# Gram product of a cross-attention kernel: three rows of three blocks and one block alone, with the diagonal of every row taken by symmetry

## The diff under test

Rows 0, 1 and 3 of S now have three blocks each (own, and two others), and row 2 has its own block alone. One tile Z holds, for each chunk, the four high blocks, a repeat of block 0, low blocks and doubled low blocks in 12 slots, arranged so that each row's operands are one strided slice. A chunk takes three high products of 390 columns, one product of 260 columns for block (2,2), which has high and low beside each other, three low products of 260 and three of 384 columns; before, it took 388, 390, 260, 260 high, 258, 260, 260, 260 low and 384, 384, 256, 256 by low. ScalarE repeats block 0 and doubles low block 0 of each chunk (VectorE does the doubling for chunk 0). The low part of block (2,2)'s column sum is added up on GpSimd and enters by one product of 2 columns. All four diagonal blocks are now added to their transposes, two and two, so two more blocks are turned. The fp32 block of chunk 0, computed before the rounded parts were there, is gone, and there is one warm-up product more. Among the copies and splits, x's second to fourth blocks move in front of those of S's rows, g's weights and x's fifth block in front of the sum of phi; T's rows are taken in the order 1, 0, 2, 3; a quarter of theta's second part goes ahead of T; and M takes T's last block last for both halves.

```diff
-    WARM_UP = 6
+    WARM_UP = 7
...
-    WHOLE_LAST = [0]
-    S_BLOCKS = [slice(0, 3), slice(1, 4), slice(2, 4), slice(0, 4, 3)]
...
+    HIGH_SLOTS, SLOTS = CB + 1, 2 * CB + 4
+    WIDE_ROWS = [0, 1, 3]
+    ROW_SLOTS = {0: slice(0, 3), 1: slice(1, 4), 3: slice(2, 5)}
+    LOW_SLOT = [6, 9, 8, 11]
+    LOW_ROW = {0: slice(10, 7, -1), 1: slice(5, 12, 3), 3: slice(8, 5, -1)}
+    OWN_PAIR = slice(2, 9, 6)
+    PAIR_TO_DOUBLE, PAIR_DOUBLED = slice(9, 12, 2), slice(5, 8, 2)
+    SLOT_TO_DOUBLE, SLOT_DOUBLED = 6, 10
+
+    OFF_SLOTS = {0: slice(1, 3), 1: slice(2, 4), 3: slice(2, 5, 2)}
+    OFF_AT = {0: slice(1, 3), 1: slice(1, 3), 3: slice(0, 3, 2)}
+    OFF_IN_S = {0: slice(1, 3), 1: slice(CB + 2, CB + 4), 3: slice(3 * CB + 2, 3 * CB - 1, -2)}
+    ZSUM_AT = {0: 1, 1: 1, 2: 0, 3: 0}
+    FILL_ORDER = [0, 2, 1, 3]
+    OFF_BLOCKS = {0: (1, 2), 1: (2, 3), 2: (), 3: (2, 0)}
...
-    T_ORDER = [1, 2, 0, 3]
-    T_BLOCKS = {1: [0, 1, 2, 3], 2: [0, 1, 2, 3], 0: [0, 1, 2, 3], 3: [1, 2, 0, 3]}
+    PAIR_NEEDS_ROWS = [1, 2, 3]
+
+    T_ORDER = [1, 0, 2, 3]
+    T_BLOCKS = {1: [0, 1, 2, 3], 0: [1, 2, 0, 3], 2: [0, 1, 3, 2], 3: [1, 2, 0, 3]}
...
-    T_BANK = {1: 0, 2: 1, 0: 2, 3: 3}
-    THETA_BANK = [7, 4, 5, 6]
+    T_BANK = {1: 0, 0: 6, 2: 1, 3: 3}
+    THETA_BANK = [7, 2, 5, 6]
...
+            def add_low(n):
+                before = Z[:, 0, LOW_SLOT[2], 0:P].bitcast(f32) if n == 1 else low_sum[:, :]
+                to = low_sum_r if n == NB - 1 else low_sum
+                if n > 1:
+                    pool.wait_ge(low_summed, n - 1)
+                nc.gpsimd.tensor_tensor(to[:, :], before, Z[:, n, LOW_SLOT[2], 0:P].bitcast(f32),
+                                        ALU.add)._wait_ge(z_split, n + 1).then_inc(low_summed, 1)
+
+            for n in range(1, NB):
+                add_low(n)
...
+            def repeat_z(n):
+                nc.scalar.copy(Z[:, n, CB, 0:P], z_blocks(n)[:, 0, :])._wait_ge(z_loaded[n], 16).then_inc(z_repeated, 1)
+
+            def double_zero(n):
+                nc.scalar.mul(Z[:, n, SLOT_DOUBLED, 0:P], Z[:, n, SLOT_TO_DOUBLE, 0:P].bitcast(f32),
...
             round_first_z()
-            for n in range(1, 5):
+            repeat_z(0)
+            for n in range(1, 4):
                 round_z(n)
+                repeat_z(n)
+                double_zero(n)
+            round_z(4)
+            repeat_z(4)
             root_variance()
-            round_z(5)
-            round_z(6)
-            round_z(7)
+            for n in range(5, 8):
+                round_z(n)
+                repeat_z(n)
+                double_zero(n - 1)
+            double_zero(7)
             round_weights(THETA_W)
             round_x(0)
+            round_x(1)
             keep_s(0)
             round_s(0)
-            round_x(1)
+            double_own()
             round_x(2)
             keep_s(1)
+            round_mirror(0)
+            round_s(1)
             round_x(3)
-            keep_s(2)
-            round_mirror(0)
+            keep_s(3)
+            round_mirror(1)
             round_phi(0)
-            round_mirror(1)
-            keep_s(3)
-            round_diagonal()
+            round_diagonal(0)
             round_phi(1)
-            round_s(1)
-            round_s(2)
+            round_s(3)
             round_mirror(2)
-            round_theta(0)
-            round_s(3)
             round_weights(G_W)
             round_x(4)
-            for n in range(3):
-                round_t(n)
+            round_diagonal(1)
+            round_t(0)
+            round_x(5)
+            round_theta(0)
+            round_t(1)
+            round_x(6)
+            round_t(2)
             round_phi_sum()
-            round_x(5)
+            round_x(7)
+            round_t(3)
             shift_x(0)
...
+            def double_first_zero():
+                nc.vector.tensor_scalar(Z[:, 0, SLOT_DOUBLED, 0:P], Z[:, 0, SLOT_TO_DOUBLE, 0:P].bitcast(f32), 2.0, None,
+                                        ALU.mult)._wait_ge(z_split, 1).then_inc(z_first_doubled, 1)
...
+            def keep_own():
+                nc.vector.tensor_tensor(S_full[:, KEPT_OWN, :], s_bank(2)[:, 0, 0:P], S_full[:, OWN_DOUBLED, :],
+                                        ALU.add)._wait_ge(own_doubled, 1).then_inc(own_kept, 1)
...
+            double_first_zero()
+            for n in range(1, 4):
+                split_z(n)
+                double_z(n)
             scales(1)
             scales(2)
-            split_z(4)
-            scales(3)
-            double_z(4)
-            scales(4)
-            split_z(5)
-            scales(5)
-            double_z(5)
-            split_z(6)
-            split_z(7)
-            double_z(6)
-            double_z(7)
-            scales(6)
-            scales(7)
+            for n in range(4, NB):
+                split_z(n)
+                double_z(n)
+            for step in range(3, 8):
+                scales(step)
             split_weights(THETA_W)
             split_x(0)
-            scales(8)
+            split_x(1)
             read_zsum(0)
             split_s(0)
-            for n in range(1, 4):
-                split_x(n)
+            keep_own()
+            read_zsum(2)
+            split_x(2)
             split_mirror(0)
-            add_diagonal()
+            read_zsum(1)
+            split_s(1)
+            add_diagonal(0)
+            split_x(3)
+            split_mirror(1)
             split_phi(0)
-            split_mirror(1)
-            split_diagonal()
+            split_diagonal(0)
             split_phi(1)
-            split_s(1)
-            read_zsum(1)
+            read_zsum(3)
+            split_s(3)
+            add_diagonal(1)
             split_mirror(2)
-            split_s(2)
-            read_zsum(2)
-            scales(9)
-            read_zsum(3)
+            split_diagonal(1)
             whole_t(0)
             sum_phi(0)
-            split_s(3)
             sum_phi(1)
+            split_t(0)
             whole_t(1)
+            split_weights(G_W)
+            split_t(1)
+            whole_t(2)
             sum_phi(2)
-            whole_t(2)
             sum_phi(3)
-            scales(10)
-            split_t(0)
-            split_t(1)
+            scales(8)
+            split_t(2)
+            split_x(4)
             whole_t(3)
             split_phi_sum()
-            split_weights(G_W)
-            split_x(4)
-            split_t(2)
+            scales(9)
             split_t(3)
             split_x(5)
+            scales(10)
             split_x(6)
+            split_x(7)
             whole_m(0)
-            split_x(7)
             split_weights(W_W)
+            whole_m(1)
             split_m(0)
-            whole_m(1)
...
-            def gram_whole(i):
-
-                last = S_BLOCKS[i].stop - 1
-                nc.tensor.matmul(s_bank(i)[:, s_bank(i).shape[1] - 1, 0:P], ZT[:, 0, i * P:(i + 1) * P],
-                                 ZT[:, 0, last * P:(last + 1) * P], start=True, stop=False)
...
             def gram_high(n, i):
-                moving, dst = row_parts(n, i, S_BLOCKS[i], slice(0, s_bank(i).shape[1]))
-                nc.tensor.matmul(dst, Z_high[:, n, i, 0:P], moving, start=(n == 0 and i not in WHOLE_LAST), stop=False)
+                nc.tensor.matmul(s_bank(i), Z[:, n, i, 0:P], Z[:, n, ROW_SLOTS[i], :], start=(n == 0), stop=False)
+
+            def gram_own(n):
+                nc.tensor.matmul(s_bank(2), Z[:, n, 2, 0:P], Z[:, n, OWN_PAIR, :], start=(n == 0), stop=False)
 
             def gram_low(n, i):
-                moving, dst = row_parts(n, i, THIRD_PASS[i], THIRD_AT[i])
-                nc.tensor.matmul(dst, Z_low[:, n, LOW_AT[i], :], moving, start=False, stop=False)
+                nc.tensor.matmul(s_bank(i)[:, OFF_AT[i], :], Z[:, n, LOW_SLOT[i], 0:P], Z[:, n, OFF_SLOTS[i], :],
+                                 start=False, stop=False)
 
             def gram_by_low(n, i):
-                lows, made = LOW_OF_ROW[i], whole_made(n, i)
-                if made:
-                    lows = slice(lows.start, lows.stop - 1, lows.step)
-                mm = nc.tensor.matmul(s_bank(i)[:, 0:s_bank(i).shape[1] - made, 0:P], Z_high[:, n, i, 0:P], Z_low[:, n, lows, :],
+                mm = nc.tensor.matmul(s_bank(i)[:, :, 0:P], Z[:, n, i, 0:P], Z[:, n, LOW_ROW[i], 0:P],
                                       start=False, stop=(n == NB - 1))
                 if n == NB - 1:
                     mm.then_inc(s_filled, 1)
+
+            def add_own_low_sum():
+                pe.wait_ge(low_summed, NB - 1)
+                nc.tensor.matmul(s_bank(2)[:, 0, P:BW], low_sum_r[:, :], Z[:, 0, 0, P:BW],
+                                 start=False, stop=True).then_inc(s_filled, 1)
...
+            def turn_diagonal(g):
+                pe.wait_ge(s_kept, 2 + g)
+                if g == 1:
+                    pe.wait_ge(own_kept, 1)
+                    pe.wait_ge(diagonal_added, 1)
```

(152 more changed lines are left out.)

82 lines of the change are left out of this document (30 added, 52 removed).

## The program it belongs to

```python
g_x     = (g_w @ x_2 + g_b).T                 # per item: x, x_2 are 512 x 1024, g_w, theta_w, phi_w 256 x 512
theta_x = (theta_w @ x + theta_b).T
phi_x   = phi_w @ x_2 + phi_b
W  = theta_x @ phi_x / 1024
y  = (W @ g_x).T
wy = w_w @ y + w_b                            # w_w is 512 x 256
out = bn_gamma * (wy - bn_mean) / sqrt(bn_var + 1e-5) + bn_beta + x
```

## Where the time went without the edit

| what | value |
|---|---|
| time, median of 3 runs (lowest to highest) | 58.87 us (58.41 to 60.06) |
| time of the profiled execution | 58.53 us |
| its span, slowest core (all cores) | 56.9 us (55.9 to 56.9) |
| TensorE busy | 52.8 us, 93% of the span |
| VectorE busy | 38.6 us, 68% |
| ScalarE busy | 29.4 us, 52% |
| GpSimd busy | 2.0 us, 3% |
| TensorE's share of the chain that ended last | 88% |

### Its profile

The page is one execution under the profiler, slowest core; times in us unless marked ns, Lnnn a source line. Parts: engine busy times, 40 slices in busy tenths (PEclk is TensorE's granted clock), DMA queues, the critical chain, the costliest instruction groups (busy, mean ns, idle before and its releaser), DMA issues.

```text
span 56.9 us, 990 instructions; the slowest of 8 cores (55.9 to 56.9 us)
## 1 busy us (share of the span) xinstructions
PE 52.8 (93%) x306; PEld 48.2 (85%) x306; DVE 38.6 (68%) x87; ACT 29.4 (52%) x59; POOL 2.0 (3%) x7
## 2 busy tenths in 40 slices
PE   2988999999999999999999999999999999999920
PEld 2968999999999987999998899888888888888910
DVE  0007877997670999979799999961395775555740
ACT  2906355753705999995289998092799100000000
POOL 3100000000000530000000000000000000000000
PEclk9999999999999999999999999999999999999997
DMA  0399789999999999510000000000000016555564
GB/s 0 76 350 181 203 286 343 245 292 348 327 316 307 335 299 393 197 40 0 0 0 0 17 0 0 0 0 0 0 0 0 0 68 248 212 196 203 191 222 147
DMA packets 4613, 8.60 MB, mean 151 GB/s; under 512 B 640, under 2 KB 1024, under 8 KB 4608
## 3 DMA queue, kind: packets, MB, share of 16 engines
q1 hardware_dynamic: 4032, 7.62, 42.9%
q10 hardware_dynamic: 576, 0.92, 4.4%
HBM read 6.43 MB, written 2.10 MB: 150 GB/s over the span
## 4 chain that ended last, share of the span: by engine, by line
PE 88%; DMA 6%; DVE 1%; issue 0%
PE bank L602 34%; PE bank L658 19%; PE bank L625 10%; PE bank L635 9%; PE bank L629 7%; DMA ZT<-ctxT_dram 6%; PE bank L750 5%; PE bank L609 1%; PE bank L643 1%; DVE ZT L481 1%; PE bank L732 0%; PE bank L649 0%
## 5 line engine op out<-in xcount | busy, mean ns | idle before, releaser
L602 PE MATMUL bank<-Z_high,L_high 128*128 128x512 f32 (+1 forms) x36 | 10.1, 365 | 0.0
L481 DVE SCALAR_TENSOR_TENSOR ZT<-bank,scale,X 128x512 f32<-128x512 f32 (+1 forms) x9 | 6.2, 691 | 3.7 <-PE bank L602 3.7
L625 PE MATMUL bank<-Z_high 128*128 128x260 f32 (+2 forms) x32 | 8.0, 346 | 0.0
L602 PEld LDWEIGHTS bank<-Z_high,L_high 128*128 128x128 f32 x36 | 6.6, 188 | 1.2
L635 PE MATMUL bank<-Z_low,Z_high 128*128 128x256 f32 (+1 forms) x32 | 7.4, 326 | 0.0
L602 PE MATMUL bank<-Z_high,L_low 128*128 128x512 f32 (+1 forms) x18 | 6.6, 365 | 0.0
L629 PE MATMUL bank<-Z_high,Z_low 128*128 128x260 f32 (+2 forms) x32 | 6.5, 300 | 0.0
L658 PE MATMUL bank<-X_high,thetaT_high 128*128 128x512 f32 x16 | 6.4, 402 | 0.0
L658 PE MATMUL bank<-X_low,thetaT_high 128*128 128x512 f32 x16 | 6.3, 392 | 0.0
L658 PE MATMUL bank<-X_high,thetaT_low 128*128 128x512 f32 x16 | 6.3, 391 | 0.0
L625 PEld LDWEIGHTS bank<-Z_high 128*128 128x128 f32 x32 | 6.3, 218 | 0.0
(11 more groups left out here) (87 smaller groups left out, 93.6 us busy)
## 6 DMA issues: line engine op xcount, KB each, us to landing
ZT<-ctxT_dram SPq DMA_DIRECT2D x8, 256.0 KB, 5.5
X<-x_dram SPq DMA_DIRECT2D x8, 256.0 KB, 10.3
out_dram<-ZT SPq DMA_DIRECT2D x4, 256.0 KB, 2.2
out_dram<-ZT ACTq DMA_DIRECT2D x3, 256.0 KB, 2.1
thetaT<-theta_wT_dram SPq DMA_DIRECT2D x1, 512.0 KB, 8.4
phiT<-phi_wT_dram SPq DMA_DIRECT2D x2, 256.0 KB, 9.6
gT<-g_wT_dram SPq DMA_DIRECT2D x1, 512.0 KB, 11.6
wT<-w_wT_dram SPq DMA_DIRECT2D x1, 512.0 KB, 12.0
```

What stands on the lines that cost most here:

```text
L481: nc.vector.scalar_tensor_tensor(out=stage[:, j, start:start + size], in0=bank[OUT_BANK[n]][:, 0:size], scalar=scale[:, j:j + 1], in1=X[:, ...
L602: last = nc.tensor.matmul(dst, stationary(s), moving(m), start=(n == 0 and q == 0), stop=(n == len(blocks) - 1 and q == len(PASSES) - 1))
L625: nc.tensor.matmul(dst, Z_high[:, n, i, 0:P], moving, start=(n == 0 and i not in WHOLE_LAST), stop=False)
```

## A guess before measuring

TensorE's own pace was taken to bound the Gram product, then VectorE before phi's sum. Net Gram gain 0.7 us less 0.2 lost gave 58.4 us; 0.3 more from the half pace's earlier end gave 58.1, range 57.4 to 58.8.

## Measured

The edit cost 3.8% of the run time.

| | before | changed |
|---|---|---|
| time, median (lowest to highest) | 59.33 us (58.41 to 60.06, 4 runs) | 60.89 us (60.71 to 61.6, 4 runs) |
| time of the profiled execution | 58.53 us | 61.6 us |
| its spans, all cores | 55.9 to 56.9 us | 57.9 to 60.0 us |

The changed kernel is slower: its time is 1.0384 of that of the kernel before (95% interval 1.032 to 1.0449), where 58.1 us had been forecast.

What follows compares the result with a forecast made beforehand.

Steps and rivals of the forecast that it cites:

- The pace of the Gram product: Gram product on TensorE: a chunk takes 1.56 us instead of 1.66, about 0.8 us less over seven chunks.
- The low sum of the lone block: Block (2,2)'s low column sum: one small TensorE product, priced together with two more turned blocks at 0.25 us.
- The two additional turned blocks: Two more blocks turned on TensorE, at 0.12 us each; with the low sum's small product 0.25 us.
- An earlier start: Chunk 0's rows: without the fp32 block ahead they start when the halves are rounded, an estimated 0.15 us earlier.
- The half pace of chunk 0: Start of the Gram product: the half pace ends earlier without the idle before chunk 0, gaining an estimated 0.3 us.
- VectorE at the sum of phi: Before phi's sum: VectorE splits it near 31.5, TensorE would be there at 31.3; 0.2 us lost, perhaps more.
- The way to be slower that was named: At T's blocks: TensorE waits 1.5 us in all for late mirrors and diagonals, time 59.4 us; no separate chance given.

## Looking back

### Why the prediction was wrong

The forecast was 58.1 us, between 57.4 and 58.8; the changed kernel took 60.89. The main cause: the change rearranges the fixed lists of VectorE and ScalarE behind the Gram product, so that TensorE, which had waited for nothing there, waits twice. It loses 0.99 us before the sum of phi and 0.63 us before L; together that is as much as the 1.66 us by which the stretch from z's second chunk to the first output tile grew (35.17 to 36.83 us). With three entries of VectorE's list put back to where they do not stand in the way (the sum of phi ahead of x's fifth block and T's last block, the last step of the scale ahead of T's last split, M's first split ahead of the sum of M's second half) and nothing else changed, the stretch took 35.60 us: 1.23 of the 1.66 us are gone. In the forecast, these two waits stood at 0.2 us and at nothing: that is the step that failed.

Step by step:

- The pace of the Gram product, four wide (about 390 columns) and eight narrow products (about 260) turned into six and four, was forecast at 1.56 us a chunk. It is 1.56. With the additions on GpSimd left out, the way from the second chunk to theta fell from 11.95 to 11.20 us, the 0.8 us of the forecast. In the changed kernel itself only 0.35 us are left.
- The low sum of the lone block was priced as next to nothing, one product of two columns. This term was mis-sized: without the additions and that product the way to theta is 0.4 us shorter (11.20 instead of 11.60), of which the product is about 0.1. VectorE's last three splits of z, each beside an addition on GpSimd, took 0.95 us instead of 0.69, ScalarE's list, which waits for the splits, ran late, and the first mirrors stood still: 0.23 us lie between the end of row 1's last product (18.02 plus its 0.18) and the mirrors at 18.43.
- The two additional turned blocks were put at 0.25 us. The stretch from theta to T grew by 0.92, of which 0.70 is the part of theta moved there: 0.22. Right.
- An earlier start (0.15 us, the fp32 block gone) did not come: chunk 0's rows start at 4.59 us before and at 4.63 in the changed kernel (medians of the cores), and on core 5 TensorE idles 0.90 us there for ScalarE's rounding. The half pace of chunk 0 did end earlier on core 5 (its products take 2.1 us instead of 2.9, though with 3362 columns instead of 3232 they are not the same ones), but the 0.3 us forecast for that were not gained either. Why the pace is halved there is open: the granted clock reads 1.00 through it (kernel before, core 5, 4 to 8 us). Chunk 1 waits until chunk 2 of z has been rounded, and that waits for the load: on five of eight cores of the kernel before TensorE already idled there for 0.3 to 1.2 us, and the second chunk starts at 7.70 us before and at 7.60 to 8.03 in all kernels without the block (medians of the cores). So time was taken out ahead of a wait that another engine ends.
- VectorE at the sum of phi was the right place to look, and the size was off: its split of that sum was expected to begin near 31.5, with TensorE there at 31.3 and 0.2 us lost. (The forecast's own terms, 30.17 + 1.8 - 0.8, give 31.2.) On core 5 the split began at 32.22, and 0.99 us were lost. Three things were missed. First, the product cannot follow the start of the split, only its end: it came 0.57 us behind the start, so of the 1.85 us between the two in the kernel before 1.28 were there to be used up. Second, from T's first row to the split VectorE needed 6.36 us instead of 4.79, 1.57 more. The count held g (1.14 us to the next entry) and x's fifth block (0.60), but not the third split of T's blocks (0.34), nor 0.4 us because phi's partial sums now stand two and two: each needs the one before it, and the next began 0.59 us later instead of 0.39. In return a split of S (0.34) and one operation of the scale (0.07) left this way, and the 0.4 to 0.5 us in which VectorE had stood idle in it were filled; the other 0.41 of the 0.8 us of idle lie ahead of T's first row and could absorb nothing. Third, VectorE can start on T only when T's first row is full, and the 0.70 us of theta now ahead of it put that off, while the sum of phi came no later in TensorE's own order. Together that is 1.57 + 0.70 - 1.28 = 0.99 us.
- The wait before L was not seen. The last step of the scale, two operations of VectorE of 0.16 us each, moved behind x's sixth block, and ScalarE idled 1.31 us for it, with the row of phi's sum, w and M behind it in its list. With that one step put two entries earlier the kernel took 1.017 times the kernel before instead of 1.0384, and L started 2.74 instead of 3.38 us after theta's third part. M's changed order, the natural suspect, is not the cause: with it undone every distance stayed the same within 0.01 us.
- The way to be slower that was named, TensorE waiting at T's blocks for mirrors and diagonals, did not happen: T's 48 products stand 0.12 us apart with no gap.

The waits hide each other. With the sum of phi alone put earlier, TensorE reached it 0.85 us sooner and then waited 1.1 us after M for ScalarE's copy of the row of phi's sum, and the kernel was no faster (1.0353 against 1.0384 of the kernel before). Part of that wait was made by the move itself, which put T's last row and with it the scale 0.49 us later. With the scale put earlier as well the same move paid 0.1 us by itself, and 0.4 us of waiting before L came back; with that eased too and the additions on GpSimd left out the time was that of the kernel before (1.0033, 0.9959 to 1.0108). So even the repaired kernel has no gain: the 0.75 us of the Gram product pay for the turned blocks (0.21) and for what still stands in the way behind it (0.15 before phi's sum, 0.08 in M, 0.22 and 0.09 at L and after). Of this, the 0.15 before phi's sum and the 0.22 before L are waits for VectorE that the list of waits does not show: on every core the product begins 0.56 to 0.58 us after VectorE's split begins, the distance at which TensorE also began after each wait that is listed.

Open: whether the last 0.15 and 0.22 us lie in the order of VectorE's list or in its length; and that 1.0384 is 2.2 us where the stretch explains 1.66. In the profiled executions the second chunk also started 0.3 us later (8.03 against 7.70), but kernels with the same beginning started it at 7.60 too.

### What to carry to other kernels

When three engines run through fixed lists, sum up the lists of the helpers between two points where the main engine needs them, from the moment at which their input is ready, and do it for every such point and not for the most crowded one. Take the moment at which the helper ends, not the one at which it begins: here 0.57 us lay between. A tiny entry (here the scale) can hold up a whole list on the engine behind it. A wait that shows in the profile may hide the next, so a fix that gives nothing is not yet a wrong fix; look where the gain went. And a saving ahead of a wait for a load was worth nothing here.

### What the runs showed of the hardware

- An addition on GpSimd that reads SBUF stretches a VectorE operation with two SBUF inputs beside it: 0.69 to 0.95 us for 128x512, next to an addition of 0.57 us for 128x128 that overlapped it by 0.40 (12.24 to 12.64); without the additions all of these splits took 0.69. The doubling ahead of that split has one SBUF input, overlapped the same addition from 12.08 and kept its 0.30 us. The Trainium skill, SBUF — State Buffer, section "SBUF: two separate sides", states that the two engines share one port pair as an exclusive lock, which a VectorE operation with two SBUF inputs needs only against a GpSimd operation that reads SBUF, and that the later one blocks fully. The trace agrees that the pair collides; it shows 0.26 us of delay for 0.40 of overlap, less than a full block, and spans on GpSimd are rough.
- On core 7 of the changed kernel TensorE waited 2.0 us for chunk 2, and the granted clock then fell to about half, that is from 2.4 to 1.2 GHz. This view gives length, busy us (and instructions) of the five engines, the granted clock, DMA share and GB/s of each stretch:

```profile
8.00:10.00 2.00, 1.53 (x6) 1.56 (x7) 0.99 (x2) 1.37 (x5) 0.56 (x1) 0.64 0.96 308
10.00:12.00 2.00, 2.00 (x9) 2.00 (x9) 1.53 (x5) 1.34 (x6) 0.56 (x1) 0.51 0.98 300
12.00:14.00 2.00, 2.00 (x15) 2.00 (x14) 1.93 (x5) 1.91 (x7) 0.73 (x2) 1.00 0.95 329
```

  That core needed 12.85 us from the second chunk to theta where the others needed 11.6 to 11.8, and it was the slowest. Cores 0 and 4, which had waited 1.2 and 1.3 us, kept the full clock, and so did a core that waited 1.7 us in the kernel with the scale earlier. The fall followed the longest of these waits; that the wait caused it is not shown by one core.
